# A vision tower's loop, rotated: patch embedding moved into the banks of the decision trees and a unit further ahead

## The chip, the cores and the metric

The kernel runs on one core of a Trainium2 chip, in one launch. The time is device microseconds from the runs; the profile is one execution of the same program. TensorE (PE) multiplies, VectorE (DVE) and ScalarE (ACT) work on its results in PSUM and on SBUF, GpSimd (POOL) does small arithmetic and gathers rows from memory, and SyncE (SP) issues the plain transfers. Each engine takes its instructions strictly in order, and semaphores tie them together.

## The reference, cut to what matters

64 images of 224x224 are cut into 196 patches of 768 values. Three steps follow, on a hidden state `h` of 256 values for each patch:

```python
h = einsum(patches, W) + b                        # embedding
h = h + attn(layernorm(h))                        # gated attention, heads of 128, rope on q and k
h = h + trees(layernorm(h))                       # 8 decision trees of depth 7

# attn: norm, uv = silu(xn @ uv_w.T) -> u, v, base; q, k = rope(base * gamma + beta)
#       kernel = relu((q @ k.T + w_rel) / sqrt(s)) ** 2 ; x * res_scale + (u * (kernel @ v)) @ o_w.T
# trees: logits = x @ W_in.T + b_in ; each tree walks from its root, left or right by the sign of a logit;
#        silu(logits) of the 8 visited nodes of a tree, times their rows of W_out, summed
```

Everything is float32. The kernel splits each operand into a high and a low part and multiplies three times (low times high, high times low, high times high).

## The kernel before

Two images make a unit (392 columns, 32 units). A turn of the loop, `body(i, n)`, works on two units side by side: the trees of unit `i` and the embedding and attention of unit `n = i + 1`. Each engine has its own list of steps for the turn, written by hand, and the lists are the schedule: there is no scheduler.

PSUM is full. `front` (two banks) carries everything of the attention side, one step after another: the embedding, the turned `h`, the norm, base, v, u, the scores, the mixing, the projection, and the turned input of the trees. `hid_ps` (four banks, `hid_ps[:, t % 2]` for tree `t`, numbered from 0) carries the logits and the visits of the trees, and `out_acc` (two banks) sums the products of all trees.

For each unit the attention side goes: `x_high` on ACT and `x_low` on DVE split the patches; `embed` on PE writes `front`; `copy_h` on ACT makes `hT`; `turn_h(n, 0)` turns it; `norm_stats` and `norm_moments` on DVE and `norm_roots` on POOL make the statistics, the last with a power on a few columns; `norm_apply` and `make_xn` on ACT; `turn_xn`, `make_base`, `make_v`, `make_u`, `scores`, `mix`, `project_o` on PE with their splits between them; `update_h`; then `turn_h(n, 1)`, a second norm, `turn_ffn_x` and `ffn_x_low`, after which the trees of that unit can start. Rotation of q is on DVE (`rotate_q`) and of k on POOL (`rotate_k`), three instructions each.

A tree `t` goes: `tree_logits` on PE, `decisions` on DVE and `silu_tree` on ACT, `tree_visits` on PE, `mask` on DVE, `hid_high` on ACT and `hid_low` on DVE, `tree_out` on PE. The leaves of the first four trees are not multiplied but gathered: `find_leaf` on PE, `leaf_number` on ACT, four indirect transfers by POOL (`fetch_rows`, with one small instruction, `held`, ahead of them), `leaf_dots` and `leaf_add` on DVE, and at the end `turn_leaf_sum` on PE and `leaf_keep` on DVE. `final` on DVE adds `out_acc`, and SP stores the unit.

The weights of the last four trees are loaded and split during the first two turns (`load_late` on SP, `split_late` on POOL), so the first turns are longer than the rest.

These lines decide where the embedding may stand: it writes `front`, and no wait but that on its input stands before it, since the list puts it behind `turn_ffn_x`:

```python
def embed(n, k):
    pe.wait_ge(x_lo_ok, n * XC + k + 1)
    ...
        last = product(front[:, m, 0:T], w, (x_hi[:, k % XRING], x_lo[:, k % XRING]), k == 0, k == XC - 1)
```

Of the kernel before, what the change touches and what calls it, by code (L numbers as in the profile page):

```python
# [32 lines left out]
P = 128  # L33
# [77 lines left out]
def vit_tower(nc, x, cols, tok_w, uv_w, o_w, in_w, out_w, rel, rope, anc, ident_in, out):  # L111
    ctx = ExitStack()
    with ctx:
# [227 lines left out]
        def _(sp):  # L341
# [62 lines left out]
            load_x(1, range(XRING, XC))  # L404
            load_late(range(LATE_EARLY, PIECES))
            load_x(2, range(XRING))
            store(0)
            with sp.Fori(1, UNITS - 2) as i:
                load_x(i + 1, range(XRING, XC))
                load_x(i + 2, range(XRING))  # L410
                store(i)
            load_x(UNITS - 1, range(XRING, XC))
            store(UNITS - 2)
# [5 lines left out]
        def _(pool):  # L419
# [24 lines left out]
            def rotate_k(n):  # L444
                if n is None:
                    return
                if first(n):
                    pool.wait_ge(tables_in, TABLE_DMAS * 16)
                rotate(pool, n, 1, k_step)

            def fetch_rows(i, s):

                if i is None:
                    return
                if first(i) and s == 0:
                    pool.wait_ge(table_ok, GATHERED * 16)
                pool.wait_ge(leaf_at_ok, GATHERED * i + s + 1)
                if GROUPS * (s + 1) > ROW_SLOTS or not first(i):
                    pool.wait_ge(leaf_added, GROUPS * (GATHERED * i + s + 1) - ROW_SLOTS)
                if s > 0 or not first(i):  # L460
                    pool.wait_ge(held_ok, GATHERED * i + s)
                pool.tensor_tensor(held[:, :], minus_half[:, 0:1], minus_half[:, 0:1], ALU.mult).then_inc(held_ok, 1)  # L462
                for g in range(GROUPS):
                    pool.indirect_dma_start(  # L464
                        row_slot(s, g), None, table,
                        bass.IndirectOffsetOnAxis(ap=leaf_at[:, s, g:g + 1], axis=0),
                        element_offset=s * P * ROW).then_inc(row_landed(i, s, g)[0], 16)

            def late_splits(i, k):

                if i is None:
                    split_late(LATE_SPLITS[0][k])
                elif first(i):
                    split_late(LATE_SPLITS[1][k])

            def body(i, n):
                fetch_rows(i, 0)
# [1052 lines left out]
```

## Time and profile before

| | us |
|---|---|
| median of 3 runs (2364.59 to 2366.96) | 2364.65 |
| the profiled execution, its own time | 2364.58 |
| its span, first to last instruction | 2362.8 |
| PE busy, share of the span | 2088.8 (88%) |
| DVE busy | 1833.7 (78%) |
| ACT busy | 1224.1 (52%) |
| POOL busy | 860.5 (36%) |
| mean granted clock of TensorE | 0.964 |

The loop runs in a steady state, so the profile is best read in one turn: its length from one store of SP to the next, then what PE waits for in it, then which instruction lets it go on. The line numbers in the rows are those of the kernel above. A helper's line (L793, L1124 to L1126) stands for many steps, which the names of the tiles tell apart. PE's busy time counts modelled ends of matmuls that overlap, so the work of a turn is better taken from its length less the idle time.

### The profile page before, as it was taken

To read this page: it belongs to the slowest core of one execution; us is meant where nothing else is said; L and a number is where in the kernel's file an instruction comes from. 1 tells how busy PE (TensorE), PEld (TensorE's weight loads), DVE (VectorE), ACT (ScalarE), POOL (GpSimd) and SP (SyncE) were. 2 spreads that over 40 slices of the span, in tenths; PEclk is the share of its full clock that TensorE was granted. 3 is DMA by queue.
4 is the path that set the end of the run, shared out by engine and by line. 5 is a ranking of instruction groups with operands and counts; after the bars stand their busy time and mean duration, and the time that the engine had idled before them with its cause. 6 is when DMAs were issued, how large, how long until landed. Compare 5 with 4: busy or idle time off the path is not lost.

```text
span 2362.8 us, 40669 instructions
## 1 busy us (share of the span) xinstructions
PE 2088.8 (88%) x12488; PEld 1897.1 (80%) x12488; DVE 1833.7 (78%) x4658; ACT 1224.1 (52%) x2573; POOL 860.5 (36%) x1001
## 2 busy tenths in 40 slices
PE   6788988999889899899989889998889998899897
PEld 5688888888778888788888788887788887788786
DVE  4478877888777888777887778887778887778886
ACT  5345555555555455554555555555545555445553
POOL 3553343323333233433233433233332334332333
PEclk8799999999999999999999999999999999999999
DMA  4221222221222122222212222212221222222122
GB/s 136 76 77 49 75 81 68 61 61 55 82 68 82 55 58 65 82 68 71 65 48 75 82 68 63 63 51 82 71 79 54 58 65 82 68 74 62 48 65 68
DMA packets 81987, 162.96 MB, mean 69 GB/s; under 512 B 17102, under 2 KB 48048, under 8 KB 81968
## 3 DMA queue, kind: packets, MB, share of 16 engines
q0 software_dynamic: 40960, 103.02, 16.0%
q1 hardware_dynamic: 41008, 59.71, 8.5%
q8 instruction: 9, 0.15, 0.0%
q14 instruction: 10, 0.08, 0.0%
HBM read 148.76 MB, written 13.90 MB: 69 GB/s over the span
## 4 chain that ended last, share of the span: by engine, by line
issue 35%; PE 22%; DVE 16%; POOL 11%; ACT 9%; another core or an unknown queue 5%; DVEq 0%; DMA 0%; ACTq 0%; POOLq 0%; SPq 0%
POOL leaf_rows L464 5%; ACT leaf_x L542 3%; POOL inv_root L436 3%; PE hid_ps L1124 3%; PE front L1159 3%; PE front L1126 2%; PE front L1124 2%; DVE leaf_sum L984 2%; PE front L1125 2%; PE hid_ps L1125 2%; PE hid_ps L1126 2%; DVE tok_major L333 2%; DVE v_lo L793 2%; POOL held L462 2%
## 5 line engine op out<-in xcount | busy, mean ns | idle before, releaser
L464 POOL DMA_INDIRECT leaf_rows<-leaf_table,leaf_at x512 | 515.3, 1007 | 167.6 <-issue 167.6
L436 POOL TENSOR_TENSOR inv_root<-to_root,minus_half 98x8 f32<-98x8 f32 x64 | 118.6, 1853 | 734.6 <-DVE to_root L833 622.1
L1124 PE MATMUL hid_ps<-ffn_x,in_lo 128*128 128x392 f32 x768 | 287.9, 375 | 58.3 <-DVE ffn_x L793 44.6
L503 ACT ACTIVATE hid_hi<-hid 128x392 fp32r<-128x392 f32 (+1 forms) x256 | 177.1, 692 | 251.6 <-PE out_acc L1126 206.5
L1124 PE MATMUL out_acc<-hid_hi,outw_lo 128*128 128x392 f32 x768 | 303.2, 395 | 0.1
L1125 PE MATMUL out_acc<-hid_lo,outw_hi 128*128 128x392 f32 x768 | 276.0, 359 | 0.0
L1126 PE MATMUL out_acc<-hid_hi,outw_hi 128*128 128x392 f32 x768 | 274.7, 358 | 0.0
L1125 PE MATMUL hid_ps<-ffn_x,in_hi 128*128 128x392 f32 x768 | 268.4, 350 | 0.0
L1126 PE MATMUL hid_ps<-ffn_x,in_hi 128*128 128x392 f32 x768 | 266.0, 346 | 0.0
L932 DVE TENSOR_SCALAR decide<-hid_ps,col 128x392 bf16<-128x392 f32 x256 | 159.1, 622 | 107.4 <-remote 40.1
L462 POOL TENSOR_TENSOR held<-minus_half 98x1 f32<-98x1 f32 x128 | 57.6, 450 | 444.1 <-ACT leaf_at L673 322.3
L793 DVE TENSOR_TENSOR hid_lo<-hid,hid_hi 128x392 fp32r<-128x392 f32 (+1 forms) x256 | 195.7, 765 | 21.5 <-ACT hid_hi L503 21.5
L1124 PEld LDWEIGHTS hid_ps<-ffn_x,in_lo 128*128 128x128 f32 x768 | 152.2, 198 | 68.6 <-DVE ffn_x L793 50.6
L948 DVE SCALAR_TENSOR_TENSOR hid<-hid_ps,hid 128x392 f32<-128x392 f32 x384 | 200.2, 556 | 0.0
L967 DVE CUSTOM_DVE_ANT_0 leaf_rows<-leaf_rows,leaf_x 98x257 f32<-98x257 f32 x512 | 197.4, 442 | 2.0 <-DMA leaf_rows<-leaf_table,leaf_at 2.0
L655 ACT ACTIVATE hid<-hid_ps,col 128x392 f32<-128x392 f32 x256 | 149.4, 584 | 61.1 <-DVE decide L932 61.1
L1124 PE MATMUL front<-uv_hi,xn 128*98 128x512 f32 x256 | 108.5, 424 | 66.4 <-ACT bases L568 42.9
L984 DVE SCALAR_TENSOR_TENSOR leaf_sum<-leaf_rows,leaf_act,leaf_sum 98x256 f32<-98x256 f32 x384 | 160.1, 479 | 0.3 <-ACT leaf_act L681 0.3
L1125 PEld LDWEIGHTS out_acc<-hid_lo,outw_hi 128*128 128x128 f32 x768 | 155.2, 202 | 0.0
L1126 PEld LDWEIGHTS out_acc<-hid_hi,outw_hi 128*128 128x128 f32 x768 | 155.2, 202 | 0.0
L1124 PEld LDWEIGHTS out_acc<-hid_hi,outw_lo 128*128 128x128 f32 x768 | 153.9, 200 | 0.9 <-issue 0.5
L793 DVE TENSOR_TENSOR x_lo<-x_raw,x_hi 128x392 fp32r<-128x392 f32 x192 | 105.6, 564 | 62.6 <-ACT x_hi L503 62.3
(143 smaller groups left out, 5832.8 us busy)
## 6 DMA issues: line engine op xcount, KB each, us to landing
x_raw<-x SPq DMA_DIRECT2D x192, 196.0 KB
out<-out_stage SPq DMA_DIRECT2D x32, 392.0 KB, 2.4
leaf_rows<-leaf_table,leaf_at POOLq DMA_INDIRECT x512
leaf_table<-leaf_rows SPq DMA_DIRECT2D x4, 256.5 KB, 4.3
out_stage<-in_w SPq DMA_DIRECT2D x4, 256.0 KB
tok_major<-tok_w SPq DMA_DIRECT2D x3, 256.0 KB, 4.8
late_raw<-out_w SPq DMA_DIRECT2D x6, 128.0 KB
u<-uv_w SPq DMA_DIRECT2D x1, 576.0 KB, 4.0
```

The lines of the kernel that those rows point to most:

```text
L436: pool.tensor_tensor(inv_root[:, 0:size], to_root[:, 0:size], minus_half[:, 0:size], ALU.pow).then_inc(roots_ok, 1)
L464: pool.indirect_dma_start(row_slot(s, g), None, table, bass.IndirectOffsetOnAxis(ap=leaf_at[:, s, g:g + 1], axis=0), element_offset=s * P ...
L503: act.activation(out, src, ACT.Copy).then_inc(done, 1)
L655: act.activation(hid_t[:, t % 2, b], hid_ps[:, t % 2, b, 0:T], ACT.Silu, bias=bias).then_inc(activated, 1)
L793: dve.tensor_tensor(out, src, hi.bitcast(F32), ALU.subtract).then_inc(done, 1)
L932: dve.tensor_scalar(decide[:, t % 2], hid_ps[:, t % 2, 0, 0:T], c(COL_B_IN + 2 * t), 0.0, ALU.add, ALU.is_gt).then_inc(decided, 1)
L948: dve.scalar_tensor_tensor(hid_t[:, t % 2, b], hid_ps[:, t % 2, 1, 0:T], VISITED[b], hid_t[:, t % 2, b], ALU.is_ge, ALU.mult).then_inc(mas ...
L967: dve.tensor_tensor_reduce(w, w, normed2[:, g], 1.0, 0.0, ALU.mult, ALU.add, leaf_logit[:, s, g:g + 1]).then_inc(dotted, 1)
L984: dve.scalar_tensor_tensor(leaf_sum[:, g], w, act, leaf_sum[:, g], ALU.mult, ALU.add).then_inc(leaf_added, 1)
L1124: pe.matmul(out, w[1], x_parts[0], start=start, stop=False)
L1125: pe.matmul(out, w[0], x_parts[1], start=False, stop=False)
L1126: return pe.matmul(out, w[0], x_parts[0], start=False, stop=stop)
```

## The change

The loop body now gets four units, `body(p, i, n, nx)`. On DVE, ACT and POOL the turn works on the trees of `i`, the attention of `n`, the splitting of the patches of `nx`, and the end of `p`. PE's turn is cut at another place: its list begins in the middle of the others' turn, with the same three kinds of work.

- `embed` writes `hid_ps[:, 0]`, the two banks of tree 6 (the seventh), instead of `front`. It runs late in the turn, after `leaf_keep` has read the turned leaf sum out of these banks, and `copy_h` reads it there. Tree 0 waits for that copy (`h_ok`).
- `turn_h(n, 0)`, the first step of the attention side, now stands behind `turn_ffn_x` and waits for `ffn_x_low` of the unit before.
- The products of trees 6 and 7 of a unit are multiplied at the seam of the turns, and `final` stands in the next turn, after `mask(i, 1)` and `decisions(i, 2)`. `leaf_keep` writes `out_stage` instead of `h_kept`, which `keep_h` can then overwrite.
- Rotation of k moves from POOL to DVE, ahead of that of q.
- `fetch_rows` is called once for each transfer, so that splits of late weights can stand between single calls in the first turns; `fetch_rows(i, 3)` moves behind the turn's end in POOL's list, and `norm_roots(n, 0)` ahead of `fetch_rows(i, 0)`.
- SP loads patches a unit further ahead. Before the loop there is one more body, which on DVE and ACT splits only the first unit's patches, and all of `uv_w` is split ahead of the first attention.

```diff
-                act.activation(hT[:, m], front[:, m, 0:T], ACT.Identity,
+                        act.wait_ge(h_turned, 4 * n)
+                act.activation(hT[:, m], hid_ps[:, 0, m, 0:T], ACT.Identity,
                                bias=c(COL_TOK_B + m)).then_inc(h_ok, 1)
...
             def keep_h(n):
-                    act.wait_ge(out_ready, n)
+                    act.wait_ge(leaf_kept, n)
...
-            def rotate_q(n):
+            def rotate_qk(n, which):
-                rotate(dve, n, 0, q_step)
+                rotate(dve, n, which, (q_step, k_step)[which])
...
             def decisions(i, t):
+                if 2 <= t < GATHERED + 2:
+                    dve.wait_ge(taken_ok, GATHERED * i + t - 1)
...
             def leaf_keep(i):
+                dve.wait_ge(out_stored, 16 * (i + 1))
-                dve.tensor_tensor(h_kept[:, :, :], hid_ps[:, 0, :, 0:T], h_kept[:, :, :],
+                dve.tensor_tensor(out_stage[:, :, :], hid_ps[:, 0, :, 0:T], h_kept[:, :, :],
                                   ALU.add).then_inc(leaf_kept, 1)
...
             def final(i):
-                dve.tensor_tensor(out_stage[:, :, :], out_acc[:, :, 0:T], h_kept[:, :, :],
+                dve.tensor_tensor(out_stage[:, :, :], out_acc[:, :, 0:T], out_stage[:, :, :],
...
             def embed(n, k):
+                elif k == 0:
+                    pe.wait_ge(leaf_kept, n - 1)
-                    last = product(front[:, m, 0:T], w, (x_hi[:, k % XRING], x_lo[:, k % XRING]),
+                    last = product(hid_ps[:, 0, m, 0:T], w, (x_hi[:, k % XRING], x_lo[:, k % XRING]),
...
             def turn_h(n, which, m):
+                    if which == 0 and not first(n):
+                        pe.wait_ge(ffn_x_lo_ok, 2 * n)
...
             def tree_logits(i, t, b):
-                if t == 0 and not first(i):
-                    pe.wait_ge(leaf_kept, i)
+                if t == 0 and not (isinstance(i, int) and i == UNITS - 1):
+                    pe.wait_ge(h_ok, 2 * (i + 2))
...
             def tree_out(i, t, m):
+                    if t == 0 and not first(i):
+                        pe.wait_ge(out_ready, i)
...
-            def body(i, n):
+            def body(p, i, n, nx):
-                fetch_rows(i, 0)
+                fetch_rows(p, 3, 0)
...
+                norm_roots(i, 1)
                 norm_roots(n, 0)
...
-            with pe.Fori(1, UNITS - 1) as i:
-                body(i, i + 1)
+            with pe.Fori(2, UNITS - 2) as i:
+                body(i - 1, i, i + 1, i + 2)
```

Three places show the new order. First the seam of the turns on PE, before. `front<-ident,leaf_x` is `turn_ffn_x`; the row behind the branch is the first product of tree 0, and the embedding follows six products later.

```order
L1180 REGISTER_ALU
L1159 MATMUL front<-ident,leaf_x 128x98 [waits normed_ok]
L1159 MATMUL front<-ident,leaf_x 128x98 x7
L1445 REGISTER_ALU
L1445 COMPARE_AND_BRANCH
L1124 MATMUL hid_ps<-ffn_x,in_lo 128x392 [waits leaf_kept,ffn_x_lo_ok]
```

The same place now, from the last product of tree 6. `front<-ident,hT` is `turn_h(n, 0)` of the next unit.

```order
L1145 MATMUL out_acc<-hid_hi,outw_hi 128x392
L1171 REGISTER_ALU
L1178 MATMUL front<-ident,hT 98x128 [waits ffn_x_lo_ok,h_ok]
L1178 MATMUL front<-ident,hT 98x128 x7
L1311 ISA [waits ffn_x_lo_ok]
L1143 MATMUL hid_ps<-ffn_x,in_lo 128x392 [waits h_ok]
L1144 MATMUL hid_ps<-ffn_x,in_hi 128x392
```

Twelve products of tree 6 have come between `turn_ffn_x` and the wait for `ffn_x_low`, the embedding is ahead of both, and the first norm of the next unit starts right here.

Second, the end of the turn on DVE, before: `h_kept<-hid_ps` is `leaf_keep`, `out_stage<-out_acc` is `final`.

```order
L793 TENSOR_TENSOR hid_lo<-hid,hid_hi 128x784 [waits hid_hi_ok]
L993 TENSOR_TENSOR h_kept<-hid_ps,h_kept 128x784 [waits h_kept_ok,leaf_turned]
L999 REGISTER_ALU
L1002 TENSOR_TENSOR out_stage<-out_acc,h_kept 128x784 [waits out_stored,leaf_kept,tree_added]
L793 TENSOR_TENSOR ffn_x<-front,ffn_x 128x392 [waits ffn_x_hi_ok] x2
```

The same place now.

```order
L806 TENSOR_TENSOR x_lo<-x_raw,x_hi 128x392 [waits x_hi_ok]
L811 REGISTER_ALU
L806 TENSOR_TENSOR x_lo<-x_raw,x_hi 128x392 [waits x_hi_ok]
L806 TENSOR_TENSOR hid_lo<-hid,hid_hi 128x784 [waits hid_hi_ok]
L811 REGISTER_ALU
L806 TENSOR_TENSOR x_lo<-x_raw,x_hi 128x392 [waits x_hi_ok]
L954 REGISTER_ALU
L963 SCALAR_TENSOR_TENSOR hid<-hid_ps,hid 128x392 [waits visits_ready]
L962 REGISTER_ALU
L963 SCALAR_TENSOR_TENSOR hid<-hid_ps,hid 128x392 [waits activated]
L806 TENSOR_TENSOR ffn_x<-front,ffn_x 128x392 [waits ffn_x_hi_ok] x2
L806 TENSOR_TENSOR hid_lo<-hid,hid_hi 128x784 [waits hid_hi_ok]
```

`final` and its wait for the last products have left the place; the splits of the patches and the mask of the last tree stand there.

Third, the rotation on DVE, before.

```order
L331 ISA
L332 TENSOR_TENSOR tok_major<-tok_major,rope_t 128x392 [waits scaled]
L333 TENSOR_TENSOR tok_major<-tok_major,rope_t 128x392
L334 ISA
L335 TENSOR_TENSOR tok_major<-tok_major 128x392 [waits q_step]
```

And now.

```order
L332 TENSOR_TENSOR tok_major<-tok_major,rope_t 128x392 [waits scaled]
L333 TENSOR_TENSOR tok_major<-tok_major,rope_t 128x392
L334 ISA
L335 TENSOR_TENSOR tok_major<-tok_major 128x392 [waits k_step]
L331 REGISTER_ALU
L332 TENSOR_TENSOR tok_major<-tok_major,rope_t 128x392 [waits scaled]
L333 TENSOR_TENSOR tok_major<-tok_major,rope_t 128x392
L335 TENSOR_TENSOR tok_major<-tok_major 128x392 [waits q_step]
```

Three instructions have come to DVE, and POOL has none of this kind left.

## Rows read from the trace of the kernel before

**Rows 1.** Timeline, SP: stores of the units 0, 30, 31 (start, length, engine...)

```profile
162.31 0.35 SPq L356 DMA_DIRECT2D out<-out_stage  x1
...
2313.86 0.35 SPq L356 DMA_DIRECT2D out<-out_stage  x1
...
2360.01 0.35 SPq L356 DMA_DIRECT2D out<-out_stage  x1
```

**Rows 2.** Waits of PE from 165 to 2290: total us, times, longest us

```profile
PE hid_ps L1338 <- DVE hid L948: 61.0, 30, 2.1
PE front L1124 <- ACT bases L568: 42.7, 29, 1.9
PE hid_ps L1124 <- DVE ffn_x L793: 40.7, 29, 1.4
PE front L1124 <- ACT v_full L589: 22.0, 28, 1.1
PE front L1159 <- issue: 19.6, 30, 0.7
```

**Rows 3.** One turn as a window: busy time of each engine, PEclk, DMA share

```profile
1160.75:1231.31 70.56, 63.91 (x391) 58.23 (x390) 57.58 (x146) 37.90 (x80) 25.54 (x28) 0.98 0.24 68
```

**Rows 4.** Timeline of that turn, PE: [idle before <-releaser] at each row's end

```profile
1168.41 0.45 PE L1124 MATMUL hid_ps<-ffn_x,in_lo 128*128 128x392 f32 x1 [1.40 <-DVE ffn_x L793]
...
1178.93 1.08 PE L1152 MATMUL front<-ident,hT 128*98 128x128 f32 x8
...
1184.48 0.34 PE L1338 MATMUL hid_ps<-leaf_steps,taken 128*98 128x1 bf16 x4 [2.00 <-DVE hid L948]
...
1190.36 0.56 PE L1159 MATMUL front<-ident,tok_major 98*128 98x98 f32 x4 [0.65 <-issue]
...
1197.34 0.47 PE L1124 MATMUL front<-uv_hi,xn 128*98 128x512 f32 x1 [1.89 <-ACT bases L568]
...
1198.29 0.63 PE L1124 MATMUL front<-uv_hi,xn 128*98 128x512 f32 x1
...
1201.55 0.39 PE L1126 MATMUL front<-uv_hi,xn 128*98 128x512 f32 x1
```

**Rows 5.** Timeline of that turn, ACT: the first norm

```profile
1185.04 1.94 ACT L542 ACTIVATE tok_major<-front,shift,inv_root 98x256 f32<-98x256 f32 x4
1186.85 1.71 ACT L552 ACTIVATE tok_major<-tok_major,xn_scale 98x256 f32<-98x256 f32 x4
```

**Rows 6.** Timeline of that turn, DVE: a leaf row and the rotation of q

```profile
1198.79 1.29 DVE L967 CUSTOM_DVE_ANT_0 leaf_rows<-leaf_rows,leaf_x 98x257 f32<-98x257 f32 x1
...
1200.01 1.39 DVE L332 TENSOR_TENSOR tok_major<-tok_major,rope_t 128x392 f32<-128x392 f32 x1
```

**Rows 7.** Timeline of the first turns, DVE: a rotation

```profile
114.09 0.56 DVE L332 TENSOR_TENSOR tok_major<-tok_major,rope_t 128x392 f32<-128x392 f32 x1
...
115.16 0.57 DVE L335 TENSOR_TENSOR tok_major<-tok_major 128x392 f32<-128x392 f32 x1
```

**Rows 8.** Timeline of the turn in rows 3, POOL

```profile
1182.56 1.92 POOL L436 TENSOR_TENSOR inv_root<-to_root,minus_half 98x8 f32<-98x8 f32 x1 [2.97 <-DVE to_root L843]
...
1184.86 0.20 POOL L462 TENSOR_TENSOR held<-minus_half 98x1 f32<-98x1 f32 x1
...
1198.77 1.02 POOL L332 TENSOR_TENSOR tok_major<-tok_major,rope_t 128x392 f32<-128x392 f32 x1 [2.80 <-ACT tok_major L580]
...
1206.18 1.27 POOL L462 TENSOR_TENSOR held<-minus_half 98x1 f32<-98x1 f32 x1 [3.90 <-DVE leaf_sum L984]
```

**Rows 9.** Instructions on the gathered rows, whole run: ns min/median/max

```profile
L464 POOL DMA_INDIRECT leaf_rows<-leaf_table,leaf_at x512: 968/973/1642, 81.8 to 2344.1; - x171
```

**Rows 10.** Timeline, POOL: last call of the last unit; last split of late weights

```profile
2344.08 1.11 POOL L464 DMA_INDIRECT leaf_rows<-leaf_table,leaf_at  x1 [0.30 <-issue]
...
144.98 1.43 POOL L428 TENSOR_TENSOR outw_lo<-late_raw,outw_hi 128x512 fp32r<-128x512 f32 x1
```

**Rows 11.** Timeline, DVE: the last gathered row of the last unit

```profile
2347.44 0.43 DVE L967 CUSTOM_DVE_ANT_0 leaf_rows<-leaf_rows,leaf_x 98x257 f32<-98x257 f32 x1 [0.90 <-DMA leaf_rows<-leaf_table,leaf_at]
```

More of the change, by code:

```diff
@@ L442, in norm_roots, with fetch_rows @@
                                        ALU.mult).then_inc(xn_scale_ok, 1)
[L444 to L451, printed above, removed]
+            def fetch_rows(i, s, g):
                 if i is None:
                     return
[L455 to L467, printed above, removed]
@@ L469, in late_splits @@
-            def late_splits(i, k):
-                if i is None:
+                if g == 0:
+                    if first(i) and s == 0:
+                        pool.wait_ge(table_ok, GATHERED * 16)
+                    pool.wait_ge(leaf_at_ok, GATHERED * i + s + 1)
+                    if GROUPS * (s + 1) > ROW_SLOTS or not first(i):
+                        pool.wait_ge(leaf_added, GROUPS * (GATHERED * i + s + 1) - ROW_SLOTS)
+                    if s > 0 or not first(i):
+                        pool.wait_ge(held_ok, GATHERED * i + s)
+                    pool.tensor_tensor(held[:, :], minus_half[:, 0:1], minus_half[:, 0:1], ALU.mult).then_inc(held_ok, 1)
@@ L1072, in body @@
                 leaf_dots(i, 2)
-                v_low(n, 2)
+                if first(n):
+                    build_toward()
                 add_rel_bias(n, 0)
+                decisions(i, 5)
                 square_relu(n, 0)
                 add_rel_bias(n, 1)
+                v_low(n, 2)
                 square_relu(n, 1)
+                v_low(n, 3)
                 kern_low(n, 0)
-                v_low(n, 3)
                 kern_low(n, 1)
+                leaf_add(i, 1)
                 mask(i, 4)
+                gate(n, 0)
@@ L1093, in body @@
                 leaf_dots(i, 3)
-                mix_low(n, 3)
-                decisions(i, 7)
-                leaf_add(i, 2)
                 mask(i, 6)
+                leaf_add(i, 3)
+                hid_low(i, 5)
                 update_h(n, 0)
-                mask(i, 7)
                 update_h(n, 1)
-                leaf_add(i, 3)
+                x_low(nx, 1)
+                x_low(nx, 2)
+                leaf_keep(i)
                 norm_stats(n, 1, 0)
                 norm_stats(n, 1, 1)
+                norm_moments(n, 1)
@@ L1104, in body @@
+                decisions(i, 7)
+                x_low(nx, 3)
+                x_low(nx, 4)
                 hid_low(i, 6)
-                norm_moments(n, 1)
-                hid_low(i, 7)
-                leaf_keep(i)
-                final(i)
+                x_low(nx, 5)
+                mask(i, 7)
                 ffn_x_low(n, 0)
                 ffn_x_low(n, 1)
+                hid_low(i, 7)
             dve.sem_inc(out_stored, 16)
-            body(None, 0)
-            body(0, 1)
-            with dve.Fori(1, UNITS - 1) as i:
-                body(i, i + 1)
@@ L1375, in body @@
                 embed(n, 5)
-                tree_logits(i, 2, 0)
+                turn_ffn_x(i, 0)
+                turn_ffn_x(i, 1)
+                tree_out(p, 6, 0)
+                tree_out(p, 6, 1)
                 turn_h(n, 0, 0)
                 turn_h(n, 0, 1)
-                tree_out(i, 0, 0)
+                tree_logits(i, 0, 0)
+                tree_logits(i, 1, 0)
+                tree_visits(i, 0)
+                tree_out(p, 7, 0)
+                tree_out(p, 7, 1)
+                tree_visits(i, 1)
+                find_leaf(i, 0)
+                tree_logits(i, 2, 0)
                 tree_logits(i, 3, 0)
```

355 lines of the change are left out of this document (188 added, 167 removed).

## The prediction, made before the changed kernel ran

> **What bounds the kernel now.** I read the stores first, since they give the length of a turn [rows 1]: unit 0 leaves at 162.31 us, unit 30 at 2313.86, unit 31 at 2360.01. So the run is 162.3 of start, 30 turns of 71.72, a tail of 46.15 for the last unit's trees, and 2.8 until the span of 2362.8 ends. The profiled execution's own time is 2364.58, 1.8 more than its span, and equal to the median of the runs, 2364.65. Of these parts only the turn is worth a closer look: 0.2 us in it are 6 us.
>
> Next the waits of PE in the steady part [rows 2]. Five waits come back in nearly every turn, and their totals of 186 us over 29.6 turns are 6.3 us a turn. The timeline of one turn [rows 4] shows four of them in their places, and the order in which they come is the order of one unit's attention side: 1.40 us for `ffn_x_low` at the seam, 2.00 for the mask of tree 2 that `find_leaf(i, 2)` needs, 0.65 between the turning of `xn` and that of `normed`, 1.89 for the base's silu, which frees the bank for `make_v(n, 1)`. After the last of them a product of the same kind takes 0.63 us (1198.29) where it takes 0.39 a little later (1201.55): the clock has fallen from 2.4 to 1.2 GHz after PE stood idle, for some 3.3 us, which costs about 1.7. This turn is 70.56 long at a granted clock of 0.98 [rows 3].
>
> Why do these waits come one after another? The two banks of `front` are the chain. They hold the embedding, and then each step of attention, of one unit, and the next embedding cannot begin before `ffn_x_low` has read the last. From the first product of the turn at 1168.41 to `turn_h` at 1178.93 [rows 4] are 10.5 us in which `front` does nothing but collect the embedding. Everything else of the chain, 70.56 - 10.5 = 60 us, is attention with trees between its steps.
>
> PE itself needs less than the turn: 70.56 - 5.94 (the four waits) - 1.7 (the slow clock) = **62.9 us of work**, with a few small gaps still in it. DVE is busy 57.58 us of the turn [rows 3], ACT 37.90, POOL 25.54. So when `front` stops setting the pace, PE does, with DVE close behind.
>
> **The embedding moves.** The number of its products (36) stays, so PE's work stays at 62.9. What changes is that they write the banks of tree 6, free after `leaf_keep`, and run while the second norm of the unit before (statistics, power, `norm_apply`) takes its time off PE. The chain in `front` shrinks from 70.6 to about 60, below PE's own 62.9. The wait of 1.40 goes because 12 products of tree 6, 2.3 us at 0.19 each (the 54 products between the two rows took 10.5 us with the visits among them), stand between `turn_ffn_x` and what needs `ffn_x_low`. The wait of 1.89 goes because after `make_base` come 12 logits products and three of tree 2, 2.9 us, ahead of `make_v(n, 0)`, where before there were six.
>
> What is late next? I walked one turn through the four lists with these durations. From `turn_h` to `norm_apply` takes 6.1 us [rows 4, 5], now with one decision between, 0.56 as other DVE instructions of this width [rows 7]; then four `norm_apply` (1.94), a quarter of `make_xn` (0.43) and the silu of tree 2 (0.5, as one `norm_apply`): 9.5 us until the logits of tree 4 may start. PE has 36 products, 8 transposes and three small steps until then, 6.8 + 1.1 + 0.8 = 8.7. So it waits **0.8**. Before that, `find_leaf(i, 0)` waits for a mask about **0.2**. The other handovers come out with 0.1 to 1 us to spare: `make_u(n, 1)` and `scores(n, 1)` about 0.1, the embedding behind `leaf_keep` about 1, the next `turn_h` behind `ffn_x_low` about 0.8. With no wait near 1.9 left, I expect the slow clock to go as well.
>
> **Rotation of k moves.** Three instructions come to DVE, 1.64 us where it is alone (114.09 to 115.73, [rows 7]). Three it had become cheaper: beside POOL's rotation the first two of q take 1.39 each instead of 0.56 (the second has the first's form), and a leaf row 1.29 instead of 0.43 [rows 6, 8, 11]. That gives back 2 x 0.83 + 0.86 = 2.5, so DVE ends 0.9 lower, near 56.7 of 64. POOL loses three instructions of about a microsecond; nobody waits for that.
>
> What is left of this meeting is a price: POOL's power (1.92) and `held` (0.20 alone, 1.27 beside DVE [rows 8]) still run. The power of the second norm now runs where DVE has `x_low(nx, 3)`, with the embedding behind it. If DVE loses there what a leaf row lost, it is 0.86; if not, nothing. I take **0.4**, the middle, since the product that wants `x_low(nx, 3)` has some slack. The rule behind it is in the Trainium skill, "SBUF — State Buffer", section "Who interferes with whom": a DVE instruction with both inputs in SBUF and a GpSimd instruction that reads SBUF exclude each other for a whole instruction. Here 1.39 against 0.56 agrees; by that rule alone `x_low(nx, 3)` could wait out most of the power's 1.92, and with a turn about 1 us longer the whole would be near 2170, an estimate.
>
> **Gathered rows.** A call takes 0.97 in the middle and 1.64 at most [rows 9], 0.30 apart [rows 10], so four take 5.1. The last one's row landed at 2347.44, 2.25 us after the end of its call at 2345.19 [rows 10, 11]. `fetch_rows(i, 2)` starts behind `leaf_add(i, 0)` and its rows are there 0.3 + 1.27 + 0.3 + 5.1 + 2.3 = 9.3 us later at the latest, without `held`'s meeting 8.2. DVE has some 15 instructions of about half a microsecond until `leaf_dots(i, 2)`, 7.4 us, and needs the last of four rows 1 us after the first. The bounds are 0 and 0.9 us on DVE, with slack behind it; I put it at nothing. The new wait in `decisions` is for DVE's own earlier result: nothing. In SP's queue the loads of the last three pieces of a unit still wait for the ring slots that `x_low(nx, 0)` to `x_low(nx, 2)` free, and `embed(nx, 3)` is three pieces of products behind these; `leaf_keep` comes half a turn and more behind the store that it now waits for. I put both at nothing; they would show as ACT waiting for `x_raw` and DVE for the store.
>
> **The sum.** A turn: 62.9 + 0.8 + 0.2 + 0.4 = **64.3**. The start: the embedding of unit 1 leaves the chain (-10.5), `final` of unit 0 moves some 8.5 into the next turn (three masks and decisions, the first statistics), and the late splits, which ended at 146.4 [rows 10], now stand ahead of `fetch_rows(0, 3)`, which then has 5.1 + 2.3 to go and DVE's last steps behind it; between 0 and 12, I take 6. So the first store is at 162.3 + 4 = 166. The last turn with attention has no embedding, -4. The tail: `final` of unit 30 takes 8.5 of it, products of unit 30's last trees add 4.3: 46.15 - 4.2 = 42. Span: 166 + 30 x 64.3 - 4 + 42 + 2.8 = 2136; with 1.8 around it **2138 us**, 9.6% less.
>
> **The rivals.**
> *The line of DVE takes over* (20%). From the scores to `update_h` I find hardly a gap in its list, so each delay (a row, POOL's power, a bank) goes straight to PE, and one long wait brings back the slow clock, 1.7. A turn of 66 to 69.5, say 68: 2138 + 30 x 3.7 = 2249. For it: 56.7 of 64 busy in strict order. Against: in the turn shown DVE's waits are for PE and ACT, which come earlier now.
> *The embedding is moved and nothing is gained* (5%): PE waits for tree masks and the base as before, since only the seam's 1.40 belonged to `front`; 71.7 - 1.4 = 70.3 a turn, 2364 - 42 = 2322; it may also end level.
> *Slower than before* (6%): the leaf chain over the turn's end. `fetch_rows(i, 3)` waits for `leaf_add(i, 1)`, which moved behind all of the scores; from there 8.2 us to the rows, then dots, sum, turned sum, `leaf_keep`, and only then embedding, `copy_h` and the next tree 0, with POOL's powers queued behind the calls. The walk leaves about 1.5 us at the dots. It decides from there, one for one: with calls of three times their length (+8 us) and both powers behind them (+2 each), a turn is 64.3 + 10 = 74, 2430. The longest call of 512 took 1.64, which speaks against it.
> *Better still* (7%): no new waits, 62.5 to 62.9 a turn, 2080 to 2096.
> The forecast itself, 63 to 66 a turn, 2099 to 2189, has 62%.
>
> **How the numbers follow.** A measurement of this kernel tells 0.2% from no change. Faster by more than that: 62 + 20 + 7 and 4 of the 5 of the second rival, 93%; level 1%; slower 6%. The range for 8 in 10 takes the forecast, most of the better case and the nearer half of DVE's: from 62.6 a turn and a start 6 shorter, 2080, to 67.5 and a start 6 longer, 2240.
>
> **What would show it.** Stores 64.3 apart; waits of PE for `ffn_x` and for the base gone from the top of its list; a wait of 0.5 to 1 us ahead of the logits of tree 4; clock near 1; rotations of 0.56 on DVE. I am wrong if the stores are over 67 apart, if PE waits for `x_lo` or `leaf_kept`, or if DVE waits for gathered rows in each turn.

## The result, and the profile after

The changed kernel takes 2253.14 us (median of 8 runs, 2246.93 to 2260.29), the kernel before beside it 2364.81. The ratio is 0.953, 95% interval 0.951 to 0.954: 4.7% faster. The forecast was 2138 and its range ended at 2240, so about half of the forecast gain is missing. The profiled execution took 2259.85, its span is 2258.0. All ratios, here and below, leave out runs more than 1.5% above the fastest of their kernel; of all the kernels here only `a_spread` has such runs.

The stores come first again. This is the timeline of SP, as in [rows 1]: the stores of unit 0, of two units in the middle, and of units 30 and 31 (merged into one row, 42.6 us apart).

```profile
166.63 0.35 SPq L356 DMA_DIRECT2D out<-out_stage  x1
...
1189.83 0.35 SPq L356 DMA_DIRECT2D out<-out_stage  x1
1258.12 0.35 SPq L356 DMA_DIRECT2D out<-out_stage  x1
...
2212.68 42.95 SPq L356 DMA_DIRECT2D out<-out_stage  x2
```

The start (166.6) and the tail (42.6) are where the forecast put them, 166 and 42. The turn is not: (2212.68 - 166.63) / 30 = 68.2, where 64.3 was forecast. So the miss is in the turn, 30 times over.

What PE waits for from the first store to 2190, as in [rows 2] (total us, times, longest us):

```profile
PE hid_ps L1366 <- issue: 52.5, 23, 3.0
PE front L1143 <- DVE hT L870: 31.7, 28, 2.1
PE front L1185 <- issue: 22.4, 26, 1.5
PE hid_ps L1143 <- ACT hid L667: 15.7, 30, 0.5
PE hid_ps L1366 <- DVE hid L963: 12.9, 5, 3.7
```

The waits for `ffn_x` and for the base are gone, as forecast; the fourth row is the forecast wait ahead of the logits of tree 4. Two waits are new, for `find_leaf(i, 3)` (L1366) and for `make_base` behind the residual (L1143 with `hT`). The one for `turn_normed` (L1185) stood in [rows 2] as L1159; it was 0.7 at most and is now up to 1.5. The turn between the two stores as a window, as in [rows 3], has PE's clock still at 0.98:

```profile
1189.83:1258.10 68.27, 63.24 (x391) 59.27 (x391) 56.66 (x149) 38.37 (x81) 20.65 (x26) 0.98 0.25 71
```

Now the place where the new waits stand. PE's timeline there: turned `xn`, the visits of tree 3, `turn_normed`, `find_leaf(i, 3)`, `make_base`, and a product behind them.

```profile
1191.24 0.89 PE L1185 MATMUL front<-ident,tok_major 98*128 98x98 f32 x8
...
1193.07 0.34 PE L1337 MATMUL hid_ps<-decide,toward 128*128 128x392 bf16 x1
1194.92 0.56 PE L1185 MATMUL front<-ident,tok_major 98*128 98x98 f32 x4 [1.51 <-issue]
...
1199.22 0.34 PE L1366 MATMUL hid_ps<-leaf_steps,taken 128*98 128x1 bf16 x4 [2.31 <-DVE taken L958]
1200.25 0.44 PE L1143 MATMUL front<-xn,uv_lo 128*128 128x392 f32 x1 [0.69 <-DVE hT L870]
...
1202.19 0.53 PE L1145 MATMUL hid_ps<-ffn_x,in_hi 128*128 128x392 f32 x1
```

And those who take PE's results, ACT first (`leaf_number(i, 2)`, `xn_high`):

```profile
1193.10 0.17 ACT L685 ACTIVATE leaf_at<-hid_ps 98x4 uint32<-98x4 f32 x1 [1.69 <-remote]
1193.77 0.50 ACT L514 ACTIVATE xn<-front 128x392 fp32r<-128x392 f32 x1 [0.49 <-remote]
```

then DVE (the mask of tree 3):

```profile
1198.12 0.57 DVE L958 SCALAR_TENSOR_TENSOR taken<-hid_ps,decide 128x392 bf16<-128x392 f32 x1 [2.53 <-remote]
```

```
PE's step           row ends   signal    late
find_leaf, tree 2    1191.28   1193.00   1.72
turn_xn, first       1191.79   1193.74   1.95
turn_xn, second      1192.13   1194.48   2.35
tree_out, tree 0     1193.22   1196.71   3.48
visits, tree 3       1193.41   1198.10   4.69
turn_normed, first   1195.47   1199.54   4.07
turn_normed, second  1196.91   1199.70   2.79
```

Elsewhere in the turn a signal of PE follows the end of its row by 0.01. In this stretch PE works on, and its signals come up to 4.7 late, in order, the last ones within a fifth of a microsecond. The norm goes through four handovers there, from PE to ACT and DVE and back, so it pays the delay several times. The Trainium skill, "Perfetto Trace Analysis", section "Tensor Engine Instruction (MATMUL, LD_WEIGHTS)", says that the end of a matmul in the profile is estimated, and that its signal goes out when PSUM has acknowledged the write; a PE row's end is thus no measured handover. The 4.69 above agrees that the row's end is not the handover; whether the acknowledgement itself came late, no run here tells.

Over the run from 170 us to the last attention turn, of the signals that can be matched to a row, about 330 of 2120 are over 0.3 late in the changed kernel, a sum of some 950 us; before it was about 140 of 2020, some 210 us. Records of some signals are missing, so these counts depend a little on how the rest is matched. In both kernels every late one came within 3.1 us of the start of one of POOL's gather calls. Not every call does it: in the same turn the four calls from 1205.15 to 1210.54 hold no signal that is on record. Here are the first and the last call of the first two trees in the turn shown, eight calls with hardly a pause:

```profile
1188.07 1.09 POOL L460 DMA_INDIRECT leaf_rows<-leaf_table,leaf_at  x1 [0.64 <-issue]
...
1197.37 0.97 POOL L460 DMA_INDIRECT leaf_rows<-leaf_table,leaf_at  x1 [0.30 <-issue]
```

The last held signals go out at 1199.54 to 1199.76, 1.2 to 1.4 after the end of the last call. So the theory to test, G: while POOL makes gathers, PE's signals are held up, and this is the 4 us. The theory's rival, O: the order of PE's list, which now has tree steps between those of the norm, blocks the norm.

### The profile page after: what moved, and what is told of

Its sections match the earlier page's. It is cut to its first block and busy times, and to the rows that moved or that the text cites. A ratio compares the mean times of both kernels' runs of the same rounds, so it can differ in the third digit from the quotient of the medians.

```text
span 2258.0 us, 40607 instructions
## 1 busy us (share of the span) xinstructions
PE 2054.1 (91%) x12488; PEld 1918.6 (85%) x12488; DVE 1825.3 (81%) x4754; ACT 1236.6 (55%) x2573; POOL 709.6 (31%) x905
## 3 DMA queue, kind: packets, MB, share of 16 engines
q0 software_dynamic: 40960, 103.02, 16.8%
## 5 line engine op out<-in xcount | busy, mean ns | idle before, releaser
L460 POOL DMA_INDIRECT leaf_rows<-leaf_table,leaf_at x512 | 535.0, 1045 | 171.7 <-issue 171.5
L439 POOL TENSOR_TENSOR inv_root<-to_root,minus_half 98x8 f32<-98x8 f32 x64 | 86.2, 1346 | 787.0 <-DVE to_root L846 422.6
L1143 PE MATMUL hid_ps<-ffn_x,in_lo 128*128 128x392 f32 x768 | 289.3, 377 | 30.3 <-ACT hid L667 15.9
L1143 PE MATMUL out_acc<-hid_hi,outw_lo 128*128 128x392 f32 x768 | 286.8, 373 | 0.7 <-DVE hid_lo L806 0.7
L1144 PE MATMUL hid_ps<-ffn_x,in_hi 128*128 128x392 f32 x768 | 276.3, 360 | 0.0
L1145 PE MATMUL hid_ps<-ffn_x,in_hi 128*128 128x392 f32 x768 | 274.3, 357 | 0.0
L1144 PE MATMUL out_acc<-hid_lo,outw_hi 128*128 128x392 f32 x768 | 264.4, 344 | 0.0
L1145 PE MATMUL out_acc<-hid_hi,outw_hi 128*128 128x392 f32 x768 | 263.8, 344 | 0.0
L459 POOL TENSOR_TENSOR held<-minus_half 98x1 f32<-98x1 f32 x128 | 26.0, 203 | 544.7 <-DVE leaf_sum L999 293.2
L1143 PEld LDWEIGHTS hid_ps<-ffn_x,in_lo 128*128 128x128 f32 x768 | 159.0, 207 | 39.5 <-ACT hid L667 23.8
L1144 PEld LDWEIGHTS hid_ps<-ffn_x,in_hi 128*128 128x128 f32 x768 | 157.8, 205 | 0.0
L1145 PEld LDWEIGHTS hid_ps<-ffn_x,in_hi 128*128 128x128 f32 x768 | 155.2, 202 | 0.0
L667 ACT ACTIVATE hid<-hid_ps,leaf_col 128x392 f32<-128x392 f32 x128 | 74.8, 584 | 141.3 <-DVE hid_lo L806 77.6
L1143 PE MATMUL front<-xn,uv_lo 128*128 128x392 f32 x320 | 118.9, 372 | 34.3 <-DVE hT L870 31.7
L1143 PEld LDWEIGHTS out_acc<-hid_hi,outw_lo 128*128 128x128 f32 x768 | 147.7, 192 | 1.0 <-DVE hid_lo L806 1.0
```

Source lines behind the costliest of these rows:

```text
L439: pool.tensor_tensor(inv_root[:, 0:size], to_root[:, 0:size], minus_half[:, 0:size], ALU.pow).then_inc(roots_ok, 1)
L460: pool.indirect_dma_start(row_slot(s, g), None, table, bass.IndirectOffsetOnAxis(ap=leaf_at[:, s, g:g + 1], axis=0), element_offset=s * P ...
L667: act.activation(hid_t[:, t % 2, b], hid_ps[:, t % 2, b, 0:T], ACT.Silu, bias=bias).then_inc(activated, 1)
L1143: pe.matmul(out, w[1], x_parts[0], start=start, stop=False)
L1144: pe.matmul(out, w[0], x_parts[1], start=False, stop=False)
L1145: return pe.matmul(out, w[0], x_parts[0], start=False, stop=stop)
```

## The experiments

All ratios are against runs of the kernel before on the same chip. These medians lie between 2363.17 and 2365.36, so the times of different runs can be set side by side.

### Without the gathers: a_nogather, b_nogather

The same edit in both kernels, here in the changed one. `row_here` is what `leaf_dots` waits for instead.

```diff
+                if not first(i):
+                    pool.sem_inc(row_here, 1)
+                    return
                 pool.indirect_dma_start(
```

> The changed kernel with the calls that gather leaf rows made for the first unit alone; for the other 31 units POOL only counts a semaphore up where each call stood, and the leaf steps work on old rows (the leaf values of these units are left out). Theory G (PE's signals arrive up to 4.7 us late while gathered rows are under way, and this is what makes the turn 68.27 instead of 64.3): the stretch from turn_xn to make_base, 9.0 us in the trace, falls to some 5, the turn to 64 to 65.5, the time to 2125 to 2175. Theory O (the order of PE's list is the cause: tree steps stand ahead of the norm's and block it): nothing in that order changes, the time stays within 2240 to 2260.

Measured: 2047.05 (2045.91 to 2052.65), ratio 0.866 (0.865 to 0.868).

> The kernel before, with the calls that gather leaf rows made for the first unit alone (the leaf values of the other units are left out), as in a_nogather. Theory G: part of the waits that the prediction read as waits for masks, the norm and the base (2.00, 0.65 and 1.89 in one turn) came from late signals, so this kernel gets faster too, by 1.5 to 4 us a turn: 2245 to 2320. Theory O: the waits of before are what their names say, 2355 to 2370.

Measured: 2256.42 (2253.45 to 2257.5), ratio 0.954 (0.953 to 0.956).

O falls: PE's list is untouched and 206 us are gone, more than G's own range said. A turn of a_nogather as a window:

```profile
1146.63:1208.29 61.66, 61.14 (x391) 57.64 (x391) 56.28 (x149) 38.12 (x81) 4.41 (x9) 1.00 0.09 26
```

61.66 at the full clock, and what PE waits for in its steady turns is one wait of 0.5 for the silu of tree 2:

```profile
PE hid_ps L1147 <- ACT hid L671: 15.1, 29, 0.5
```

Of 2185 signals of PE none is over 0.3 late here, nor one of 2200 in b_nogather. So the calls cost the changed kernel 68.3 - 61.7 = 6.6 a turn; 4.5 of it are the three waits shown above (1.51, 2.31, 0.69). It is not POOL's power queued behind the calls, which a rival of the prediction named: in the turn shown above POOL stands idle 13.22 and 11.14 us for the inputs of its two powers. The kernel before loses 108 us by the calls, about 3.5 a turn. Its waits without calls:

```profile
PE hid_ps L1342 <- DVE hid L952: 60.1, 30, 2.0
PE hid_ps L1128 <- DVE ffn_x L797: 40.7, 29, 1.4
PE front L1163 <- DVE xn L797: 19.5, 30, 0.7
```

Beside [rows 2] the masks and `ffn_x` are as they were, but the base (42.7) is missing, and of `v_full` (22.0) 5.9 are left. The 1.89 ahead of `make_v(n, 1)`, which the prediction laid to the two banks of `front`, was this hold: in the kernel before, the signal of `make_base` comes 2.7 behind its row in nearly every turn (1193.01 and 1195.73 in the turn of [rows 4]), and ACT, which makes the base's silu, waits for it.

```profile
ACT bases L566 <- remote: 114.8, 26, 4.6
```

Between the two kernels without calls lie 209 us: that is what the whole change is worth where no rows are gathered, against 227 forecast.

### The same bytes without the index: a_plainrows

```diff
+                if not first(i):
+                    pool.dma_start(row_slot(s, g), table[s * P:s * P + HALF, :]).then_inc(row_landed(i, s, g)[0], 16)
+                    return
                 pool.indirect_dma_start(
```

> The changed kernel with each gather of the units behind the first replaced by a plain transfer on the same queue of POOL, the same 98 rows of 2052 bytes from fixed places of the table (the choice of the row is left out). If the bytes or their landing in SBUF hold up PE's signals, the time stays near 2253, 2235 to 2265. If it is the making of the gathers' descriptors, it goes to where a_nogather is, 2125 to 2175. Theory O: 2240 to 2260.

Measured: 2049.78 (2049.08 to 2050.29), ratio 0.867 (0.865 to 0.868). The bytes are not it. The queue carries exactly what it carries in the changed kernel, 40960 packets and 103.02 MB:

```profile
q0 software_dynamic: 40960, 103.02, 16.5%
```

and no signal of PE is late. Only POOL's part differs: four calls take 2.24 together here (0.56 each), where a gather call takes 0.97 to 1.1 and a pause of 0.3.

```profile
1145.08 2.24 POOL L461 DMA_DIRECT2D leaf_rows<-leaf_table  x4 [0.35 <-issue]
```

So it is neither the bytes nor the queue. What is left is the making of gathers by index, or that the gathered rows lie scattered where the plain ones lie side by side; this run does not part the two. The Trainium skill, "SBUF — State Buffer", section "Who interferes with whom", says of SBUF's ports that a DMA never contends with a compute engine and that PE waits on nobody. The plain rows agree, 2.7 us of 2047. Beside the gather calls PE's matmuls go on too, but its signals come late, up to 4.69; no run here shows whether a port has to do with it.

### Does each signal cost? a_fewsig

```diff
-                last.then_inc(tree_added, 1)
+                if m == DC - 1:
+                    last.then_inc(tree_added, 1)
```

> The changed kernel, with tree_out signalling once a tree (behind its second half) instead of twice; the waits on it are halved to match. In the changed kernel late signals of PE come out one after another, about 0.72 us or 1.44 us apart, and four of the eleven between turn_xn and make_base are tree_out's. If each signal costs its own 0.72 there (theory S), two fewer save 1.4 to 2.9 us a turn, 2165 to 2215. If the signals are merely held until the calls are through (theory H), the end of the hold stays where it is, 2240 to 2262.

Measured: 2271.79 (2267.23 to 2279.55), ratio 0.961 (0.958 to 0.964). No gain, even 0.8% more, above the top of the range of H. S falls: fewer signals don't shorten the hold; it ends when the calls end, in one turn at 1202.37 to 1202.57 behind a last call that ended at 1201.03.

### Calls further apart: a_paced, a_late1, a_split0

a_paced puts a power between calls.

```diff
                 pool.indirect_dma_start(
+                if s < 2 and g < GROUPS - 1 and not first(i):
+                    pool.tensor_tensor(paced[:, :], pace[:, :], minus_half[:, :], ALU.pow).then_inc(paced_ok, 1)
```

> The changed kernel, with a power on a scratch tile (1.0 to 1.6 us of POOL) between the single calls of the first and the second tree's rows. The same eight calls then stretch over some 18 us instead of 10. If late signals need calls that follow each other closely (the trace shows them only from the third call on), none is over 1.5 us late and the turn falls to 64 to 66, 2130 to 2190. If each call holds signals for its own length, they are late for the longer stretch and the turn stays or grows: 2250 to 2320.

Measured: 2366.69 (2353.55 to 2375.93), ratio 1.001 (0.999 to 1.003). A miss on the time, not on the hold: in one turn the signals of `turn_xn` are at most 0.3 late, and over the run about 50 of 2000 are over 0.3 and none over 1.5. But the rows come late, and DVE, in strict order, now stands before them for some 10 us a turn:

```profile
DVE leaf_rows L991 <- DMA leaf_rows<-leaf_table,leaf_at: 291.9, 204, 3.5
...
PE front L1152 <- DVE qk L815: 71.9, 29, 4.2
PE front L1152 <- DVE hT L879: 71.0, 30, 2.5
```

Calls with pauses don't hold signals up much; pauses in every place just cost more than they give. a_late1 has one pause, where the rows have time:

```diff
                     pool.wait_ge(leaf_at_ok, GATHERED * i + s + 1)
+                    if n is not None:
+                        pool.wait_ge(res_added, 2 * n + 1)
...
-                fetch_rows(i, 1, 0)
+                fetch_rows(i, 1, 0, n)
```

> The changed kernel with one wait more: the second tree's rows are fetched only when the first half of the residual is added, so that four calls instead of eight fall on the first norm. Theory G: turn_normed is signalled less than 2 us late instead of 4, the norm's stretch gets 2 to 3 us shorter, and some of it comes back at make_v, where the calls now run: 2165 to 2225. Theory O: no gain, 2250 to 2275, since rows come later and nothing else changes.

Measured: 2133.34 (2131.96 to 2140.1), ratio 0.903 (0.901 to 0.905), better than its range. One wait on POOL gives 120 us. The calls of the two trees are 5 us apart now (1192.19 to 1197.25), the clock is full, and a turn takes 64.5 or a little less:

```profile
1188.90:1253.40 64.50, 61.93 (x391) 57.65 (x391) 56.36 (x149) 38.08 (x81) 21.35 (x26) 1.00 0.26 75
```

Of the long waits only that for `turn_normed` is left, 1.2 a turn:

```profile
PE front L1187 <- DVE xn L808: 36.2, 29, 1.7
```

a_split0 goes at that. `gap` is a small instruction that carries the wait; `n` is handed to the third call of tree 0 and the first of tree 1.

```diff
+                if n is not None and g == 2:
+                    pool.wait_ge(xn_turned, 2 * n + 2)
+                    pool.tensor_tensor(gap[:, :], minus_half[:, 0:1], minus_half[:, 0:1], ALU.mult).then_inc(gap_ok, 1)
                 pool.indirect_dma_start(
```

> a_late1, with the last two of the first tree's four calls held back until turn_xn is signalled. In a_late1 PE still waits 1.2 us a turn ahead of turn_normed, since the signals of turn_xn are 1.8 to 2.1 us late. By theory G two calls hold nothing up and this wait goes: 2095 to 2128. If the held calls then catch turn_normed, or the rows come late for the dots that follow the residual: 2130 to 2170.

Measured: 2109.88 (2106.79 to 2114.35), ratio 0.893 (0.891 to 0.894). The wait ahead of `turn_normed` is gone, and what PE waits for in a steady turn is little:

```profile
PE front L1152 <- DVE kern_parts L815: 26.2, 27, 1.3
PE hid_ps L1152 <- ACT hid L676: 15.0, 29, 0.5
```

This version is 6.4% under the changed kernel and 10.7% under the one before. It is the fastest that computes everything.

### Where the pause must not be: a_late1b, a_spread, b_late2

a_late1b waits for `base_ok` instead of `res_added`.

```diff
-                        pool.wait_ge(res_added, 2 * n + 1)
+                        pool.wait_ge(base_ok, n + 1)
```

> a_late1 with the second tree's rows fetched still later, behind the base's silu (base_ok) instead of the first half of the residual, 2 to 3 us. Theory G: the norm was free of these calls already, so nothing is gained there, and the rows of the second and third tree come later for their dots: 2133 to 2190. If the hold at make_v mattered: 2100 to 2130.

Measured: 2274.91 (2268.27 to 2284.4), ratio 0.964 (0.961 to 0.966): 142 us worse than a_late1 for calls that start some 3 us later, far beyond its range. It is not the hold, which is no longer than in a_late1 (about 250 us in sum against 330). DVE waits for rows 132.5 us instead of 46.2, and PE for steps of DVE around the scores, which come behind these rows:

```profile
DVE leaf_rows L984 <- DMA leaf_rows<-leaf_table,leaf_at: 132.5, 141, 2.1
...
PE front L1145 <- DVE kern_parts L808: 37.5, 29, 1.3
PE front L1145 <- DVE bases L898: 25.5, 29, 1.4
PE front L1145 <- DVE qk L808: 16.2, 21, 1.2
```

So the place of the calls is worth several us a turn in either direction: too early and they hold the norm, too late and the dots stand in DVE's line.

a_spread held the third tree's rows back too.

```diff
+                    if n is not None and s == 2 and not first(i):
+                        pool.wait_ge(biased, PAIR * n + 1)
...
-                leaf_dots(i, 2)
...
                 leaf_add(i, 1)
+                leaf_dots(i, 2)
```

> a_late1, and the third tree's rows too are fetched later, behind the first add_rel_bias, with their dots moved behind leaf_add(i, 1) on DVE, so that the second tree's and the third tree's calls no longer follow each other. By theory G the signals of make_u come on time and DVE's waits for rows (1.6 us a turn in a_late1) end: 2095 to 2128. If the hold only moves on to the mixing, nothing is gained: 2130 to 2165.

Measured: 2289.3 and 2319.5 (and 2339.06 and 2356.65), ratio 0.975 (0.967 to 0.982). Not the gain that G promised, and worse than the other range too. In its timeline (of an execution of 2339.06) eight calls follow each other again, 1182.79 to 1194.01: the third tree's have been pushed onto the fourth's. But these eight hold nothing: no signal that can be matched is over 0.3 late in such a stretch, in any turn. What leads PE's list instead is a tree mask that comes late:

```profile
PE hid_ps L1147 <- DVE hid L967: 86.1, 29, 3.1
```

The dots that were moved stand in DVE's strict order; whether they make the mask late was not tested.

b_late2 tried the same in the kernel before.

```diff
-                fetch_rows(i, 2)
                 rotate_k(n)
+                fetch_rows(i, 2)
```

> The kernel before, with the rotation of k ahead of the third tree's rows in POOL's list, so that these four calls no longer follow the second tree's but come behind the rotation, some 6 us later. Theory G expects part of what b_nogather gained, 1 to 3 us a turn: 2275 to 2335. If before's waits near 1185 to 1197 come from its one pair of banks alone, nothing is gained: 2350 to 2385.

Measured: 2450.96 (2448.85 to 2456.25), ratio 1.037 (1.036 to 1.039): slower, against both ranges. The hold itself went, as G has it: 16 of 2024 signals are over 0.3 late, 6 us in sum, and ACT's base is gone from PE's list. But the time did not follow. The third tree's calls now begin at 1165.22 and the fourth's end at 1177.29, DVE waits 107.5 us for rows, where the kernel before has 2.0, and a new wait leads PE's list:

```profile
PE front L1124 <- DVE bases L883: 95.1, 30, 4.1
```

Here too eight calls follow each other, and none of these stretches holds a signal that can be matched. So G as it was put is too wide: eight calls in a row are not enough for a hold. What else it takes, in what PE or the others do beside them, is open.

### Does the store beside the calls matter? a_latestore, a_split0_latestore

In the changed kernel the store of a unit (1189.83) goes out beside the calls, which could be why the hold is longer than before.

```diff
                 sp.wait_ge(out_ready, i + 1)
+                if not isinstance(i, int) or i <= UNITS - 3:
+                    sp.wait_ge(res_added, 2 * (i + 2) + 1)
```

> The changed kernel, with the store of a finished unit held back until the first half of the residual is added, some 10 us, so that its 392 KB no longer go out beside the first tree's calls. If the hold on PE's signals is worse in the changed kernel than before because this store meets the calls (theory W), it gets shorter and the turn falls by 1.5 to 4 us: 2130 to 2210. If the calls alone set it, nothing changes: 2240 to 2262.

Measured: 2267.79 (2265.3 to 2281.97), ratio 0.961 (0.957 to 0.965).

> a_split0 with the same later store. Theory W: the little that is left of the hold shrinks, 2075 to 2100. Calls alone: 2103 to 2118.

Measured: 2148.03 (2141.86 to 2155.51), ratio 0.910 (0.907 to 0.912). W falls in both: the later store gains nothing and costs 15 and 38 us. Why the calls hold more in the changed kernel is left open.

### The rotation of k: a_kpool, a_late1_kpool, a_nogather_kpool

The same edit on three kernels: rotation of k back on POOL.

```diff
+                rotate_k(n)
                 fetch_rows(i, 2, 0)
...
-                rotate_qk(n, 1)
                 rotate_qk(n, 0)
```

> The changed kernel, with the rotation of k put back on POOL, between the second and the third tree's rows, and that of q alone on DVE. By the prediction's step DVE loses three instructions of 0.56 and has two of 0.56 become 1.39: level on DVE, and PE does not wait for it, so 2235 to 2275. The third tree's rows come some 2.5 us later behind it; if their dots decide, it is slower, 2275 to 2330. If the rotation on DVE was what lengthened the turn, it is faster, 2140 to 2220.

Measured: 2369.72 (2358.1 to 2372.66), ratio 1.003 (1.001 to 1.004), over all three ranges.

> a_late1 with the rotation of k back on POOL, behind the second tree's rows and ahead of the third's, and that of q alone on DVE. If where k is rotated costs PE nothing (the prediction's step), it stays near a_late1, 2125 to 2160. If POOL's calls stand ahead of the rotation, k comes some 2 to 4 us later, qk_low with it, and scores waits for it in each turn: 2180 to 2260.

Measured: 2281.13 (2274.52 to 2290.25), ratio 0.966 (0.964 to 0.969), 148 more than a_late1 and above both ranges.

> a_nogather (rows gathered for the first unit alone, the leaf values of the others left out) with the rotation of k back on POOL, so that no call stands ahead of it or beside it. This is the price of the rotation alone. The prediction's step had it within DVE's slack: 2040 to 2070. If beside POOL the rotation of q and of k come late enough for scores to wait in each turn, 1 to 2 us: 2075 to 2110.

Measured: 2083.4 (2077.21 to 2085.56), ratio 0.880 (0.878 to 0.883). Without calls the rotation on POOL costs 36 us: a turn of 62.50 against 61.66, which is 25, and the rest in the start. The time lies in the second range, but PE's new wait is not the one named there: it is 0.5 for `v_full`.

```profile
PE front L1154 <- ACT v_full L613: 16.3, 30, 0.6
```

So on VectorE it is worth about 0.8 a turn by itself. With calls it is worth 117 to 148, since POOL then takes the calls and the rotation in turn. In a_late1_kpool that is not a longer hold (about 230 us in sum against 330 in a_late1), and the wait for `v_full` grows to 2.1:

```profile
PE front L1152 <- ACT v_full L611: 61.9, 30, 2.1
```

How the rest divides into later rows and a later k was not taken apart.

## Why the prediction was wrong, step by step

- **The start and the tail** (166 and 42): 166.6 and 42.6. Right.
- **The waits that go**: `ffn_x` (1.40) and the base (1.89) are gone. The first fits the reason given, the products of tree 6 in between. The second was misread: b_nogather loses it without any change of the banks.
- **The work of PE**, 62.9: a_nogather has 61.66 with a wait of 0.5 in it. Too high by some 1.7. For the kernel before the size was right: the turn of b_nogather (68.26 on average, 2208.46 - 160.74 over 30), less the 4.8 that PE waits in it and the slow clock in half of the turns, is about 62.7. So PE's work did not stay, as the prediction has it; what made it less was not tested, and the rotation of k, worth 0.8 a turn with the wait in it, is at most a part.
- **The wait ahead of the logits of tree 4**, 0.8: 0.5 in place, in 30 turns. Right in kind. The **0.2** ahead of `find_leaf(i, 0)` does not show: in a_nogather the 0.5 is the only wait that comes back.
- **DVE**: the six rotations take 0.56 to 0.57 each, and DVE is busy 56.66 of the turn; 56.7 was forecast. That PE gains nothing by it was wrong: 0.8 a turn.

```profile
1204.73 0.57 DVE L332 TENSOR_TENSOR tok_major<-tok_major,rope_t 128x392 f32<-128x392 f32 x1 [0.17 <-ACT tok_major L592]
...
1206.30 0.56 DVE L332 TENSOR_TENSOR tok_major<-tok_major,rope_t 128x392 f32<-128x392 f32 x1
```

- **POOL's power beside `x_low(nx, 3)`**, 0.4: the instruction takes 0.57 as elsewhere. POOL's power runs beside it, 1240.69 to 1241.74, and nothing was lost, here or in any other turn (0.56 to 0.57); the term is zero, and the dearer case of 2170 falls with it.

```profile
1240.69 1.05 POOL L439 TENSOR_TENSOR inv_root<-to_root,minus_half 98x4 f32<-98x4 f32 x1 [13.22 <-DVE to_root L846]
...
1241.39 0.57 DVE L806 TENSOR_TENSOR x_lo<-x_raw,x_hi 128x392 fp32r<-128x392 f32 x1 [0.23 <-ACT x_hi L514]
```

- **Gathered rows**, 0: this is the step that failed. As far as it went it was right, DVE's wait for rows is 0.2 us from the first store to 2190. But it asked only when the rows arrive. It took POOL's calls to cost nobody anything while they run, and took every handover from PE to come at the end of PE's row. The runs put 6.6 a turn in its place (68.27 against 61.66). In the terms of the sum: 61.2 + 0.5 + 6.6 = 68.3. The sign was in [rows 2] already, as the waits for the base and `v_full`: ahead of the base ACT itself waited for "remote", with PE's row long over. The wait of L1159 "issue", 0.65, was no sign of it: b_nogather has it unchanged (19.5).
- **The slow clock that goes**: it stayed. PE stands for 2.31 and 0.69 before 1200.25, and the product at 1202.19 takes 0.53 instead of 0.34: 1.2 instead of 2.4 GHz (granted clock 0.57 from 1201 to 1205), as ahead of [rows 4]'s 1198.29. It costs 1.5 rather than the 1.7 of the prediction: in b_nogather turns with and without it alternate, 69.07 (1184.73 to 1253.80) and 67.59 (1253.80 to 1321.39), with the same waits of PE. In a_late1, without the waits of 2.31 and 0.69, the granted clock of the turn is 1.00.
- **The last turn with attention**, -4: 67.56 against 68.2, so -0.7. The embedding that is missing there was the cover of the second norm, and PE waits for the norm instead, 2.56 at 2199.21.

The sum with the measured sizes: 2138 + 30 x (68.2 - 64.3) + 4 for the last turn, which is in the mean of 68.2, + 0.6 + 0.6 = 2260; the profiled execution has 2259.85.

Of the rivals, the one on DVE's line named 2249, which is close to the time, but not its mechanism: DVE's waits in the turn are for PE's signals. The mechanism of the forecast, the embedding off the chain, fits the 209 us between the kernels without calls; 36 of them go with the rotation of k (a_nogather_kpool), and no run moves the embedding alone. What failed most is one missing term, and a_late1 and a_split0 show that two waits on POOL win most of it back. That a_late1 comes to 2133, near the forecast of 2138, is chance: its turn is made of 61.7 and a rest of the hold, not of the terms of the sum.

## What to carry to other kernels

The end of a matmul's row is not yet its handover. Where the one who waits for it starts later than the row ends, and no instruction explains that, set the times of the semaphores beside the rows, and look at what another engine does in that stretch. In this kernel the calls that gather by index had to go away from a norm that goes to and fro between engines, but not so far that their rows came late; pauses in every place cost more than they gave. One wait in POOL's queue was worth 120 us here, and the same wait 3 us later lost 22.

## What was not expected of the hardware

Gather calls on POOL can hold up PE's signals, up to 4.69 us behind the ends of PE's rows in the stretch shown, beside eight calls in a row; the last signals go out 1.2 to 1.4 us after the last call (it ends at 1198.34, signals at 1199.54 to 1199.76). Without calls none is late. Calls alone are not enough: in b_late2 eight in a row hold none, and what else it takes is open. A plain transfer of the same rows on the same queue holds nothing up: none of 2184 signals is late. A gather call of 98 rows takes POOL 0.97 us and a pause of 0.30, the plain one 0.56.
